# Twelve maxima pairs of head group 0, not three, taken during the last key chunks

**Trace summary.** The page is one execution under the profiler, slowest core; times in us unless marked ns, Lnnn a source line. Parts: engine busy times, 40 slices in busy tenths (PEclk is TensorE's granted clock), DMA queues, the critical chain, the costliest instruction groups (busy, mean ns, idle before and its releaser), DMA issues.

```text
span 888.5 us, 10942 instructions; the slowest of 8 cores (877.9 to 888.5 us)
## 1 busy us (share of the span) xinstructions
PE 745.1 (84%) x3882; PEld 315.2 (35%) x3882; DVE 545.6 (61%) x882; ACT 460.4 (52%) x964; POOL 154.2 (17%) x172
## 2 busy tenths in 40 slices
PE   3697978785969896998979788878998899899988
PEld 2354544432444321333423123223333433333434
DVE  6687688879945577765454767666676563521201
ACT  1223434231535653675653445556774465889682
POOL 4103233023310203110002201231111002411000
PEclk9888989896989996999989879999999999999989
DMA  8967466702040302345313030645302020430000
GB/s 212 300 168 172 71 179 129 99 1 51 10 60 1 48 0 52 86 78 90 78 64 79 1 60 1 83 61 101 48 1 48 1 37 0 96 48 1 1 1 24
DMA packets 37085, 58.60 MB, mean 66 GB/s; under 512 B 6375, under 2 KB 25191, under 8 KB 35747
## 3 DMA queue, kind: packets, MB, share of 16 engines
q1 hardware_dynamic: 31798, 43.87, 25.8%
q0 software_dynamic: 2064, 10.88, 4.4%
q10 hardware_dynamic: 3168, 3.15, 1.3%
HBM read 46.03 MB, written 11.80 MB: 65 GB/s over the span
## 4 chain that ended last, share of the span: by engine, by line
PE 62%; DVE 22%; ACT 6%; issue 5%; DMA 4%; SPq 0%; POOL 0%; DVEq 0%; ACTq 0%; POOLq 0%
PE ps L744 13%; PE ps L732 11%; DVE maxima L1348 10%; PE ps L710 8%; PE ps L898 6%; PE ps L796 6%; PE ps L911 3%; DMA k_stage<-in_x 3%; ACT arena L1082 3%; PE ps L866 2%; PE ps L857 2%; PE ps L833 2%; PE ps L966 2%; PE ps L845 2%; PE ps L814 1%
## 5 line engine op out<-in xcount | busy, mean ns | idle before, releaser
L1348 DVE TENSOR_REDUCE maxima<-ps 128x2 f32<-128x1024 f32 x256 | 312.0, 1223 | 158.6 <-PE ps L710 157.8
L1082 ACT ACTIVATE arena<-ps 128x512 f32<-128x512 f32 x512 | 276.4, 600 | 183.9 <-PE ps L732 182.5
L732 PE MATMUL ps<-q_stage,k_stage 99*128 99x512 bf16 x512 | 164.9, 399 | 23.2 <-ACT arena L1082 14.2
L710 PE MATMUL ps<-k_max,q_max 64*128 64x512 bf16 x512 | 104.9, 409 | 58.7 <-DVE maxima L1348 58.4
L744 PE MATMUL ps<-arena,v_stage 128*32 128x512 f32 x1024 | 142.4, 630 | 0.0
L732 PEld LDWEIGHTS ps<-q_stage,k_stage 99*128 99x128 bf16 x512 | 35.7, 98 | 177.3 <-ACT arena L1082 99.0
L621 POOL TENSOR_TENSOR arena<-arena,tab 128x256 f32<-128x256 f32 x48 | 34.4, 745 | 320.1 <-issue 182.6
L710 PEld LDWEIGHTS ps<-k_max,q_max 64*128 64x128 bf16 x512 | 24.8, 94 | 155.3 <-DVE maxima L1348 120.0
L796 PE MATMUL ps<-wqkv,xT 128*128 128x512 f32 x148 | 74.0, 625 | 6.5 <-issue 2.4
L655 POOL TENSOR_TENSOR e_sb<-e_sb,rsum 128x512 f32<-128x512 f32 x38 | 39.4, 1038 | 176.0 <-DVE rsum L1440 176.0
L898 PE MATMUL ps<-e_sb,w 128*128 128x256 f32 (+3 forms) x240 | 60.2, 393 | 2.0 <-ACT e_sb L1138 2.0
(11 more groups left out here) (140 smaller groups left out, 755.3 us busy)
## 6 DMA issues: line engine op xcount, KB each, us to landing
k_stage<-k_parts SPq DMA_DIRECT2D x96, 128.0 KB, 5.6
k_parts<-k_stage SPq DMA_DIRECT2D x16, 384.0 KB, 6.0
k_max<-k_parts SPq DMA_DIRECT2D x48, 128.0 KB, 6.3
v_in<-v_tiles SPq DMA_DIRECT2D x16, 256.0 KB, 6.3
k_stage<-in_x ACTq DMA_DIRECT2D x6, 512.0 KB, 7.7
wqkv<-in_wqkv POOLq DMA_DIRECT2D x2, 1536.0 KB, 12.2
w<-in_w POOLq DMA_DIRECT2D x2, 1364.0 KB, 10.6
v_tiles<-v_in SPq DMA_DIRECT2D x4, 512.0 KB, 7.3
```

What stands on the lines that cost most here:

```text
L710: ins = mm(ps[:, bank + rg, :], q_max[r, hg % 2, hp, w * P:w * P + P], k_max[r, hp, ch * CQ:ch * CQ + CQ], start=True, stop=True)
L732: mm(ps[:, score_bank(hg, jt, h), :], k_stage[0:KALL, k % RING, h, at:at + P], q_stage[0:KALL, hg % 2, h, :], start=True, stop=True).then_ ...
L1082: nc.scalar.activation(probs[:, e % PROBS, :], ps[:, score_bank(hg, jt, h), :], ACT.Exp).then_inc(a_exp, 1)
L1348: v.tensor_reduce(maxima[:].rearrange("p (r x) c -> p r x c", r=2)[:, :, hp * QW + w, ch:ch + 1], ps[:, bank:bank + 2, :], AX.X, ALU.max). ...
```

**Timings so far.**

- time, median of 3 runs: 891.36 us (889.62 to 894.06)
- the profiled execution: its time: 890.55 us
- its span, slowest core (core 3): 888.5 us
- spans of the 8 cores: 877.9 to 888.5 us
- TensorE matmul / VectorE / ScalarE / GpSimd busy: 84% / 61% / 52% / 17%
- the maxima reductions of VectorE, 256 of them: 312.0 us busy, 1223 ns each
- granted TensorE clock, core 3: 0.937 of full speed

**Task.**

```python
x = L0_attn_x
xn = _layernorm(x)
# full attention: b, n = 1, 4096; 16 heads, d = 16; gated weights
qkv = xn @ (g_qkv * qkv_weight).T
dots = einsum('bhid,bhjd->bhij', q, k) * DIM ** (-0.5)
attn = softmax(dots, axis=-1)                      # needs the maximum over all 4096 keys
out = einsum('bhij,bhjd->bhid', attn, v)           # then the output product and bias
# two local layers: q, k, v, l2norm, rotary; attention in windows of 128; gelu-gated MLP
x = x + attention(xn) + local(xn)
```

**Modification.** Twelve pairs are taken in the chunks: two in chunk 5, four in chunk 6, six in chunk 7, each at a point of its own (0 to 5). Phase 0 keeps 52, spread over the same 29 slots. TensorE waits for the reductions that are out before a chunk is transposed into the same banks, and for ScalarE's copy of the next chunk's transposes before a pair that follows them. The function called by the two engines at each point is `early_maximum`; the pairs themselves (`max_scores`, `max_reduced`) are as before.

```diff
-EARLY = 3
+EARLY_POINTS = {5: (4, 5), 6: (0, 3, 4, 5), 7: (0, 1, 2, 3, 4, 5)}
+EARLY = sum(len(points) for points in EARLY_POINTS.values())
...
-def early_parts(c, place):
-    n = EARLY // PLACES
-    return range(n * place, n * place + n) if c == NC - 1 else []
+def early_before(c, point):
+    return sum((at, p) < (c, point) for at, points in EARLY_POINTS.items() for p in points)
+
+def is_early(c, point):
+    return point in EARLY_POINTS.get(c, ())
...
             def chunk_transposed(c):
                 pe.wait_ge(v_xn, c + 1)
                 after(pe, a_xnT, c)
+                after(pe, v_mx, early_before(c - 1, 2))
...
-            def early_maxima(c, place):
-                for i in early_parts(c, place):
-                    max_scores(0, i)
+            def early_maximum(c, point):
+                if is_early(c, point):
+                    if point >= 2 and c + 1 < NC:
+                        pe.wait_ge(a_xnT, c + 2)
+                    max_scores(0, early_before(c, point))
...
                 chunk_values(c, 0)
+                early_maximum(c, 0)
                 take(first, [2, 3])
-                early_maxima(c, 0)
+                early_maximum(c, 1)
                 if c + 1 < NC:
                     chunk_transposed(c + 1)
                 take(second, [0, 1])
                 split_product(split_of[c, False, 1])
-                early_maxima(c, 1)
+                early_maximum(c, 2)
                 take(second, [2, 3])
                 chunk_values(c, 1)
+                early_maximum(c, 3)
                 take(third, [0, 1])
-                early_maxima(c, 2)
+                early_maximum(c, 4)
...
                 take(third, [2, 3])
+                early_maximum(c, 5)
...
-            def early_maxima(c, place):
-                for i in early_parts(c, place):
-                    max_reduced(0, i)
+            def early_maximum(c, point):
+                if is_early(c, point):
+                    max_reduced(0, early_before(c, point))
...
                 split(split_of[c, False, 0])
                 take(first, [0, 1])
+                early_maximum(c, 0)
                 if c + 2 < NC:
                     normalised(c + 2)
                 take(first, [2, 3])
-                early_maxima(c, 0)
+                early_maximum(c, 1)
                 take(second, [0, 1])
                 split(split_of[c, False, 1])
-                early_maxima(c, 1)
+                early_maximum(c, 2)
                 take(second, [2, 3])
+                early_maximum(c, 3)
                 take(third, [0, 1])
-                early_maxima(c, 2)
+                early_maximum(c, 4)
...
                 take(third, [2, 3])
+                early_maximum(c, 5)
```

**Effect.** Change in run time: +2.2%.

The changed kernel takes 911.07 us (median of 4 runs, 909.23 to 913.11), the kernel before 892.41 in the same comparison: ratio 1.0223, 95% interval 1.0198 to 1.0249. It is slower by about 19 us; 896 was predicted, with a range up to 902. Some executions show a lower granted clock on the cores of one die or both and take longer; they are left out of the times in this text.

A forecast was written before the change was run, and what follows sets the result against it. Chunks 5 to 7 were taken as set by TensorE, then a chain through VectorE, and phase 0 largely by VectorE. Terms +5 +1 +6 -7 = +5 us on 891.4 gave 896 us, with 8 chances in 10 for 887 to 902.

The forecast's parts named there:

- 12 expected: Chunks 5 to 7: what the new pairs were to cost there, as terms of +5, +1 and +6 us.
- Phase 0 gives back 7 us: Phase behind the chunks: nine pairs leave it, 11 us of VectorE work, of which two thirds, 7 us, is gained.
- The first pair waits 5 us for `q_max`: Chunk 5, ahead of the projections: TensorE waits from about 99.3 to 104.5 for 16 rows of q_max, 5 us.
- Chunk 5 costs 6 us in all: Chunk 5: the 5 us wait at q_max, and about 1 us for two more pairs there.
- In chunks 6 and 7, five of seven pairs lie on the chain at 1.22 us each, 6 us: Chunks 6 and 7: seven pairs are new; five count at 1.22 us, as one pair of banks prevents overlap; 6 us.
- Later phases carry the difference through unchanged: Phases after phase 0: they keep their work and should pass the difference on unchanged; no size of its own.

**Why the prediction was wrong.**

The forecast was a small loss, 5 us, to 896 us with a range to 902; 911.07 was measured, a loss of 19. The main cause is that TensorE and VectorE, each with one in-order queue, stall each other at the new pairs: the chunks got 15.5 us longer (28.1 to 43.6 us, every core at least 14), and phase 0, the phase behind them that takes the other pairs of head group 0, gave back hardly anything (0.8 us). That the order matters is shown with the same twelve pairs in full and only two reductions put ahead of the local layer's norms in VectorE's queue: the kernel took 900.6 us, 10.5 less than the change, and the chunks 38.4, 5.2 less. Of the 14 us by which the forecast missed, phase 0 makes about 6 (7 expected back, 0.8 seen in the median core), the chunks 3.5 (12 expected, 15.5 seen), and the rest is that the slowest core lost more than the median one.

- *Phase 0 gives back 7 us.* This step failed outright. It was worked out from VectorE's busy share (15.2 and 19.6 of 20 us) and 11 us of reductions. With nine pairs of phase 0 cut to 8 keys and nothing else changed, the kernel took 892.7 us beside 891.7, ratio 1.0015 (0.9985 to 1.0045). VectorE's work in one window fell from 15.80 to 11.01 us of 17, while TensorE's granted clock there fell from 1.00 to 0.60; over the whole phase it was 0.84 to 0.86 on six cores, after 0.87. In the change the same stretch is 120.0 us where it was 120.7. The phase was read as largely VectorE's. It goes with TensorE's clock as well: in the change, 115.7 us on the core at 0.94 and 124.2 on the one at 0.84. In the run with nine pairs cut the two cores that kept 0.88 took 118.8 and 118.9, so the clock accounts for about 2 of the missing 7 us, an estimate; no run changed the clock alone, and what else holds the phase stays open.

- *The first pair waits 5 us for `q_max`.* Mis-sized: 0.9 us on the slowest core, up to 2.8 on others. I had read the eight projections behind chunk 5's last values as all behind the point; four of them were ahead of it. The loads were timed to within 2 us: the rows were expected at 104.5, and the pair began at 102.6 on core 7 and 105.4 on core 3.

- *Chunk 5 costs 6 us in all.* Its two pairs alone, added to the kernel before, made the chunks 5.3 us longer, and the time went from 890.4 to 898.3, with an interval for the ratio of 0.998 to 1.014. The size held by luck, through other waits than the one named (2.23 us for the first reduction among them).

- *In chunks 6 and 7, five of seven pairs lie on the chain at 1.22 us each, 6 us.* Only the work was counted, not the order. The reduction of one pair stands behind the norms of the local layer in VectorE's queue; the next pair on TensorE needs the same banks and waits 6.28 us, and chunk 7's split products wait behind it. From chunk 6's second split to chunk 7's first it is 14.5 us, after 5.2. With the nine new pairs cut to 8 keys but all places and waits kept, the kernel still took 903.9 us: about 11 us for order and waits, 7 for the work.

- *No single wait explains it.* The two pairs with the 6.28 us wait, alone on the kernel before, cost 3 us in the two runs there are, since TensorE had a gap of 4.3 us just behind them in which part of it is made up. With chunk 5's, the third of chunk 6 and chunk 7's pairs beside them that gap is used up: from chunk 7's first split to its second it is 9.4 us in the change and 7.5 with the two pairs alone (10.0 before). In the chunks the costs about add up: chunk 5's two pairs alone add 5.3 us, these two of chunk 6 4.7, chunk 7's three new ones alone 1.7 (895.9 us, beside 892.2), and the change without chunk 5's pairs has 5.1 us less than the change.

- *Later phases carry the difference through unchanged.* True for most cores (629.2 to 629.8 us from the end of the maxima to the last score product), not for the one that ends last: core 7 has 635.2, and 123.8 in phase 0. It ran at a mean granted clock of 0.923; core 5 of the same execution, at 0.944, had 115.7 and 629.8. So in the profiled executions the median core lost 14 us (885.0 to 898.9) and the slowest 22 (888.5 to 911.0). The split products behind the 6.28 us wait took 3.78 us where 1.88 is usual, at a granted clock of 0.73 from 131 to 140 us. The Trainium skill, "TensorE: Matmul & The Clock Gate", Part 1, says that the clock is throttled by default and released by activity; these rows agree. Why some cores kept a lower clock over the rest is not settled, and no run varied the clock alone.

**What to carry to other kernels.**

Work put into an idle stretch of one engine is paid for where two in-order queues meet: for each hand-over ask what stands ahead of it in the other engine's queue, and what stands behind the waiting instruction in this one, above all where one pair of banks serves them all. A high busy share doesn't mean that less work makes a stretch shorter: nine pairs of phase 0, emptied in place, brought nothing that could be measured, and TensorE's granted clock was lower beside it. And the slowest core can lose more than the median one, here 22 us and 14.

**What the runs showed of the hardware.**

Small VectorE operations took several times as long while GpSimd was at work. In the change the steps of 128 x 32 at 123.26 and 124.49 took 1.20 and 1.19 us beside a GpSimd operation from 123.15 to 125.63; with the norms moved back to 126.67, behind the same GpSimd operation (it ended at 126.59 on that core), the same steps took 0.19 us. The maxima reductions did not slow: one at 124.63, beside that operation, took 1.23 us, its usual time. The GpSimd operation there:

```profile
124.11 2.48 POOL L633 TENSOR_TENSOR arena<-arena,tab 128x512 f32<-128x512 f32 x2
```

The Trainium skill, "Trainium Architecture — The Big Picture", "What this means for kernel authors", tells of a port pair that VectorE and GpSimd share under an exclusive lock; both operations work in SBUF, and the two timelines agree with it.

With less work in the pairs TensorE's granted clock fell: 1.00 to 0.60 in one window of core 3, when nine pairs were cut short, and 0.60 to 0.72 on all eight cores, after 1.00 on all. A mean of 0.60 is mostly the lower of the two levels (1.2 of 2.4 GHz). The stretch as a whole came out as long as before; by the two cores that kept 0.88 and took 2 us less, the clock took back part of the gain, which no run isolated. Cores of one execution with the same program differed in it: over phase 0 of the changed kernel from 0.84 to 0.94, and by 8.5 us of 120.
